# Moving vector-engine work between slots of a batch, and empty steps ahead of its loop, in the second layer of an audio tower

**Trace summary.** How to read it: one execution, slowest core, us unless ns; L and a number is a source line. 1 busy time by engine, 2 the same in 40 slices (tenths; PEclk the granted TensorE clock), 3 DMA queues, 4 the chain that set the end, 5 groups by cost and what they waited for, 6 DMA issues and landing times. The chain is left out here.

```text
span 2872.9 us, 61983 instructions
## 1 busy us (share of the span) xinstructions
PE 2457.7 (86%) x17032; PEld 1571.2 (55%) x17033; DVE 2026.1 (71%) x5677; ACT 1410.4 (49%) x2864; POOL 1300.9 (45%) x2065
## 2 busy tenths in 40 slices
PE   4699999999999958999700289999999999999998
PEld 3577888888788735776500024444444444444444
DVE  4778888888888733333268478877777877777883
ACT  3334444443444313444323157666666666666764
POOL 1356666566666634666667223333333223333321
PEclk9899999999999978999955589999999999999999
DMA  3233232323323325555388222222222222222220
GB/s 124 82 118 82 74 89 71 86 74 80 84 74 88 68 81 122 134 132 137 103 256 270 62 64 77 76 68 72 76 70 73 69 74 73 72 76 68 76 56 18
DMA packets 338969, 262.10 MB, mean 91 GB/s; under 512 B 166848, under 2 KB 300000, under 8 KB 338720
## 3 DMA queue, kind: packets, MB, share of 16 engines
q1 hardware_dynamic: 312736, 219.75, 28.8%
q0 software_dynamic: 26112, 41.13, 4.4%
HBM read 105.46 MB, written 123.83 MB: 80 GB/s over the span
## 5 line engine op out<-in xcount | busy, mean ns | idle before, releaser
L2107 ACT ACTIVATE big<-ps,cst 128x384 int32<-128x384 f32 x1152 | 604.8, 577 | 240.2 <-PE ps L1918 237.8
L2215 DVE TENSOR_REDUCE negmax<-ps 128x1 f32<-128x384 f32 x1152 | 582.1, 547 | 178.5 <-PE ps L1896 131.0
L340 PE MATMUL ps<-ffx,wa_hi 128*128 128x384 f16 x1152 | 378.1, 329 | 8.3 <-DVE h L1148 6.0
L1932 PE MATMUL ps<-big 128*32 128x384 f32 x2304 | 253.8, 513 | 0.4 <-ACT big L2107 0.4
L914 ACT ACTIVATE silu<-ps 128x384 f32<-128x384 f32 x192 | 94.3, 491 | 254.3 <-PE ps L340 254.0
L778 PE MATMUL ps<-wdown,gu 128*128 128x192 f32 x1152 | 203.7, 328 | 1.8 <-DVE pos_odd L1119 1.1
L1439 DVE TENSOR_TENSOR gu<-ps,stacks 128x512 f32<-128x512 f32 x56 | 58.8, 1050 | 199.7 <-PE ps L1316 199.7
L340 PEld LDWEIGHTS ps<-ffx,wa_hi 128*128 128x128 f16 x1152 | 112.4, 98 | 146.3 <-issue 81.6
L778 PEld LDWEIGHTS ps<-wdown,gu 128*128 128x128 f32 x1152 | 189.8, 191 | 2.4 <-issue 1.2
L340 PE MATMUL ps<-ffx,wa_lo 128*128 128x384 f16 x576 | 188.5, 327 | 0.0
L340 PE MATMUL ps<-ffx,wb_hi 128*128 128x384 f16 x576 | 188.3, 327 | 0.0
(11 more groups left out here) (360 smaller groups left out, 6263.8 us busy)
## 6 DMA issues: line engine op xcount, KB each, us to landing
big<-routed_y_scratch SPq DMA_DIRECT2D x32, 576.0 KB, 4.9
h_scratch<-h SPq DMA_DIRECT2D x48, 288.0 KB, 4.3
h2r<-h_scratch SPq DMA_DIRECT2D x32, 288.0 KB, 4.2
base_scratch<-h SPq DMA_DIRECT2D x32, 288.0 KB
big<-base_scratch SPq DMA_DIRECT2D x32, 288.0 KB, 3.1
h_even<-h_scratch SPq DMA_DIRECT2D x32, 288.0 KB, 2.7
parts_scratch<-decay SPq DMA_DIRECT2D x96, 96.0 KB, 1.8
parts_scratch<-qk_min SPq DMA_DIRECT2D x192, 48.0 KB, 2.0
```

The lines of the kernel that those rows point to most:

```text
L340: last = nc.tensor.matmul(out_, w, a, start=i == 0, stop=i == len(terms) - 1)
L1932: last = nc.tensor.matmul(ct[k * 32:k * 32 + 32], v1[par_][m][:, at:at + 2 * DH], pT[(4 * s + k) % 12].bitcast(F32), start=m == 0, stop=m ...
L2107: nc.scalar.activation(pT[n % 12], T[n % 2], ACT.Relu, scale=LOG2E * BITS, bias=cst[:, K_QSC:K_QSC + 1]).then_inc(p_ready.sem, 1)
L2215: nc.vector.tensor_reduce(negmax[:, s % NT, h % 2, h // 2:h // 2 + 1], S[n % 2], AX.X, ALU.max, negate=True).then_inc(max_ready.sem, 1)
```

**Old kernel.**

- median of 3 runs: 2874.94 us (2873.68 to 2875.36)
- the profiled execution: 2874.73 us, its span 2872.9 us
- granted TensorE clock, mean: 0.935
- TensorE busy: 2457.7 us, 86%
- vector engine busy: 2026.1 us, 71%
- ScalarE busy: 1410.4 us, 49%
- GpSimd busy: 1300.9 us, 45%

**Computes.**

```python
def fake_quant_sym8(x):                      # x = layernorm(h)
    scale = jnp.maximum(jnp.max(jnp.abs(x)) / 127.0, 1e-08)
    q = jnp.clip(jnp.round(x / scale), -128.0, 127.0) * scale
    return x + jax.lax.stop_gradient(q - x)

def integer_approx_softmax(x):
    z = x * LOG2E
    z = z - jnp.max(z, axis=-1, keepdims=True)
    zi = jnp.floor(z)
    zf = z - zi
    p = jnp.exp2(zi) * (1.0 + zf)
    return p / jnp.sum(p, axis=-1, keepdims=True)

xq = fake_quant_sym8(x)
Q = (xq @ Wq + bq).reshape(B, N, H, D).transpose(0, 2, 1, 3)   # K and V alike; 12 heads of 16
logits = jnp.einsum('bhnd,bhmd->bhnm', Q, K)
ctx = jnp.einsum('bhnm,bhmd->bhnd', integer_approx_softmax(logits), V)
h = h + ctx.transpose(0, 2, 1, 3).reshape(B, N, H * D) @ Wo + bo
h = h + gelu(layernorm(h) @ in_weight.T + in_bias) @ out_weight
```

**Patch.** Three things change in the second layer. (1) The vector engine's parts go to other slots: the four quantising passes of batch b + 3 from (s, k) = (5, 3), (6, 1), (7, 3), (8, 1) to (1, 1), (2, 1), (5, 1), (8, 1); the first context's inverse, product and transpose from (3, 3), (4, 1), (4, 3) to (5, 1), (5, 3), (6, 1); the layer-norm statistics of the first two tiles run as soon as those tiles are there, at (2, 3), and only the third tile's at (3, 1), with one more step of the semaphore. (2) GpSimd copies the kept statistics one batch further ahead, at the end of its step. (3) Ahead of all else in the vector engine's part of the layer stand 24 empty steps, each an increment of a semaphore that nobody waits for.

```diff
--- before.py
+++ after.py
@@ -141,6 +141,11 @@
         def stand(eng):
 
             eng.sem_inc(passed, 1)
+
+        def fill(eng, n):
+
+            for _ in range(n):
+                stand(eng)
 
         def live(b):
 
@@ -1632,7 +1637,7 @@
         res_landed = sig("res_landed", 16)
         hbo_ready = sig("hbo_ready", base=1)
         h4_ready = sig("h4_ready", 2, base=2)
-        ln4_stat = sig("ln4_stat", 2)
+        ln4_stat = sig("ln4_stat", 3)
         ln4_rstd = sig("ln4_rstd", 2)
         xn4_ready = sig("xn4_ready")
         xn4T_psum = sig("xn4T_psum", 2)
@@ -1810,7 +1815,7 @@
                     pool.wait_ge(cx_split.sem, cx_split.nth(b, 2 * j + 1))
                     nc.gpsimd.tensor_tensor(cx16[:, :, DH:2 * DH], c32, cx16[:, :, 0:DH], ALU.subtract).then_inc(cx_split.sem, 1)
 
-                def step(b, attn, nxt, n2, n3, f):
+                def step(b, attn, nxt, n2, n4, f):
                     if attn:
                         maxima_parts(b, 1)
                     if f is not None:
@@ -1826,12 +1831,12 @@
                         deviation(f)
                     if attn:
                         split_context(b, 0)
-                    if n3:
-                        statistics(b + 3)
                     if nxt:
                         maxima_parts(b + 1, 0)
                     if attn:
                         split_context(b, 1)
+                    if n4:
+                        statistics(b + 4)
 
                 nc.gpsimd.partition_all_reduce(allmax[:], absmax[:, 0:1], P, RMAX).then_inc(allmax_ready.sem, 1)
                 statistics(0)
@@ -1847,11 +1852,12 @@
                 for i in range(3):
                     split(1, i)
                 maxima_parts(0, 0)
+                statistics(3)
                 step(0, True, True, True, True, None)
-                with pool.Fori(1, B - 3) as b:
+                with pool.Fori(1, B - 4) as b:
                     step(b, True, True, True, True, b - 1)
-                for b in range(B - 3, B + 1):
-                    step(b, b < B, b + 1 < B, b + 2 < B, b + 3 < B, b - 1)
+                for b in range(B - 4, B + 1):
+                    step(b, b < B, b + 1 < B, b + 2 < B, b + 4 < B, b - 1)
 
             @block.tensor
             def _(pe):
@@ -2244,12 +2250,14 @@
                     nc.vector.tensor_tensor(h4[par_][:, t0:t1, :], Q[q][:, 0:(t1 - t0) * D].rearrange("p (t d) -> p t d", d=D),
                                             hbo[:, t0:t1, :], ALU.add).then_inc(h4_ready.sem, 1)
 
-                def norm_statistics(f, par_):
-                    dve.wait_ge(h4_ready.sem, h4_ready.nth(f))
-                    for t in range(NT):
+                def norm_statistics(f, par_, c):
+                    dve.wait_ge(h4_ready.sem, h4_ready.nth(f, c + 1))
+                    for t in range(2 * c, min(2 * c + 2, NT)):
                         last = nc.vector.bn_stats(st[:, t, :], h4[par_][:, t, :])
                     last.then_inc(ln4_stat.sem, 1)
-                    dve.wait_ge(ln4_stat.sem, ln4_stat.nth(f, 1))
+                    if c == 0:
+                        return
+                    dve.wait_ge(ln4_stat.sem, ln4_stat.nth(f, 2))
                     stand(dve)
                     for t in range(NT):
                         last = nc.vector.bn_aggr(mv[:, t, :], st[:, t, :])
@@ -2274,6 +2282,8 @@
                     if t == 0:
                         dve.wait_ge(out_stored.sem, out_stored.before(e))
                     nc.vector.tensor_tensor(ho[:, t, :], Q[q][:, 0:D], h4[par_][:, t, :], ALU.add).then_inc(ho_ready.sem, 1)
+
+                QUANT = [(1, 1), (2, 1), (5, 1), (8, 1)]
 
                 def step(b, par_, first, attn, nxt, n3, f, e):
                     q0, q1 = par_, 1 - par_
@@ -2291,46 +2301,40 @@
                                 turn_context(f, 2, False)
                             if k == 3 and s == 2 and f is not None:
                                 add_attention(f, 1 - par_, 0, q0)
+                                norm_statistics(f, 1 - par_, 0)
                             if k == 1 and s == 3 and f is not None:
                                 add_attention(f, 1 - par_, 1, q1)
-                                norm_statistics(f, 1 - par_)
-                            if k == 3 and s == 3:
-                                if attn:
-                                    context_inverse(b, par_, 0, first)
-                                if e is not None:
-                                    add_ffn(e, par_, 1, q0)
-                            if k == 1 and s == 4:
-                                if attn:
-                                    context(b, 0, first)
-                                if nxt:
-                                    scale_values(b + 1, 1 - par_, 0, q1)
+                                norm_statistics(f, 1 - par_, 1)
+                            if k == 3 and s == 3 and e is not None:
+                                add_ffn(e, par_, 1, q0)
+                            if k == 1 and s == 4 and nxt:
+                                scale_values(b + 1, 1 - par_, 0, q1)
                             if k == 3 and s == 4:
-                                if attn:
-                                    turn_context(b, 0, first)
                                 if f is not None:
                                     normalise(f, 1 - par_)
                                 if e is not None:
                                     add_ffn(e, par_, 2, q0)
                                 if nxt:
                                     scale_values(b + 1, 1 - par_, 1, q1)
+                            if k == 1 and s == 5 and attn:
+                                context_inverse(b, par_, 0, first)
                             if k == 3 and s == 5:
                                 if f is not None:
                                     split_low(f, q0)
-                                if n3:
-                                    quantise(b + 3, 0)
-                            if k == 1 and s == 6 and n3:
-                                quantise(b + 3, 1)
+                                if attn:
+                                    context(b, 0, first)
+                            if k == 1 and s == 6 and attn:
+                                turn_context(b, 0, first)
                             if k == 3 and s == 6 and attn:
                                 context_inverse(b, par_, 1, first)
                             if k == 1 and s == 7 and attn:
                                 context(b, 1, first)
                             if k == 3 and s == 7 and attn:
                                 turn_context(b, 1, first)
-                            if k == 3 and s == 7 and n3:
-                                quantise(b + 3, 2)
-                            if k == 1 and s == 8 and n3:
-                                quantise(b + 3, 3)
-
+                            if n3 and (s, k) in QUANT:
+                                quantise(b + 3, QUANT.index((s, k)))
+
+                fill(dve, 24)
                 dve.wait_ge(allmax_ready.sem, allmax_ready.nth(0))
                 nc.vector.tensor_scalar(qscale[:], allmax[:], 1.0 / 127.0, 1e-8, ALU.mult, ALU.max).then_inc(qscale_ready.sem, 1)
                 dve.wait_ge(qscale_ready.sem, qscale_ready.nth(0, 1))
```

**Forecast.** TensorE was taken to bound the second layer, busy 804.33 of 850 us. The sum was 2874.9 - 44 (stall) - 3 (moves) + 2 (empty steps) = 2830 us, 8 times in 10 within 2814 to 2872.

**After the run.** Change in run time: -0.67%.

The changed kernel takes 2853.66 us (median of four runs, 2852.06 to 2856.38) against 2874.31 us before: ratio 0.9933, 95% interval 0.9916 to 0.995. It is faster by 0.7%, 20.7 us, where 45 us had been forecast (2874.9 to 2830).

What follows compares the result with a forecast made beforehand.

Steps and rivals of the forecast that it cites:

- That the stall at the loop's jump depends on where the code lies: Vector engine's two-batch loop, second layer: the 3.71 us stall depends on code placement and mostly goes, about 7 in 10.
- That the stall costs 3.66 us a time, 44 us in all: Jump back of the vector engine's loop: 39.56 us with it against 35.90 without; 12 x 3.66 = 44 us saved.
- The empty steps' own cost: The 24 empty steps in the vector engine's program: under 2 us, entered as + 2 us in the sum.
- That the moves gain 0 to 0.3 us a batch, some 3 us in all: Moved passes and first context fill early holes of the vector engine and relieve the middle: some 3 us over the layer.
- The way to slower: Stall stays, early passes delay maxima and third context 0.5 us a batch: 16 us, giving 2891 us; slower with 0.09.

**Why the prediction was half right: the stall went, but the moves were no gain.**

**The main cause.** The kernel went from 2874.3 to 2853.7 us. These 20.7 us are a saving of about 39 us less a loss of about 17 us; the last 1.2 us are what the time of before differs by between two sets of runs (2874.3 and 2875.6 us). The saving is the empty steps': added alone to the kernel before they gave 2836.5 us instead of 2875.6 us. The loss is the moves': without the empty steps they gave 2894.3 us. And the loss has one seat, the first context: put back in its old slots, with all else as changed, the kernel took 2825.7 us instead of 2853.7 us.

**That the stall at the loop's jump depends on where the code lies.** This step held. The prediction had read 12 stalls of 3.71 us on the vector engine, at the place of the jump, with no releaser ("issue"), and held it likely that 24 empty steps take them away. They are gone in each of the six kernels with the steps and there in both without. The instruction queue has 33 packets instead of 93, five fewer a jump on average, so the stall of 3.7 us went with a fetch of some 40 KB of code. The Trainium skill's page "Runtime: NRT & Kernel Launch", section "Instruction fetch mechanics", says that an engine's code comes in blocks of 16 KiB, of which only two are held, and that a taken branch to a target outside them has to fetch before it goes on. By that rule a loop can fit into what is held at one place and not at another. The packets agree in that code is fetched at the jumps at one place and not at the other; the 40 KB are about two and a half such blocks. Where the boundary lies wasn't measured: only 0 and 24 steps were run.

**That the stall costs 3.66 us a time, 44 us in all.** Slightly too much. The steps alone gave 39 us, with the moves in both 2894.3 - 2853.7 = 41 us. The prediction took 35.90 us, read from one batch without a jump, from the 39.56 us of the batch with it. But batches of 35.9 and 36.1 us take turns even where there is no stall, and the jump falls into the longer kind: 39.56 - 36.12 = 3.44 us a time, 12 x 3.44 = 41 us. The stall multiplied was also one of the longer ones: all 12 together are 42.5 us of standing still, less than the 44 us put down for them. The empty steps' own cost had been put at up to 2 us without a row; no run separates it, and with 39 us measured beside a sum of 41 it is lost in the scatter of the runs.

**That the moves gain 0 to 0.3 us a batch, some 3 us in all.** This step failed. They cost 17 to 19 us, 0.5 to 0.6 us a batch. The prediction looked at which engine is full (TensorE, 95% of the loop's time) and where the vector engine has holes, and took a move into holes for harmless. It didn't follow a moved part to whoever waits for it next. The first context's product releases GpSimd, whose program has the context's split ahead of the maxima's parts for the next batch. Before, the split was long done and GpSimd had the parts ready 2.4 us before TensorE came for them. After, GpSimd stood waiting for the product for 9.69 us. In the last 1.6 us of that the maxima lay ready. Then it had 1.0 us of split and 1.7 us of parts to do, so the parts began 2.7 us behind the last maximum instead of 0.2 us, and TensorE waited 0.72 us in each batch. Two kernels show that it is this order: with the maxima's parts ahead of the split on GpSimd, and the context's transpose two slots later, the time was 2832.7 us; with nothing changed but the product ahead of two subtractions on the vector engine it was 2838.8 us. Both against 2853.7 us. In the steady part of the layer the proof is closer: twenty batches took 729.5 us in the changed kernel, 713.9 and 716.5 us in these two, and 713.5 us with the context in its old slots.

**What the moves bring.** The idea that holes early in the batch are worth filling was right for the quantising passes. With the first context in its old slots, all other moves together made the kernel 2836.5 - 2825.7 = 10.9 us faster than the empty steps alone; with only the passes put back, and the context late, it was 14.8 us slower than the changed kernel. Whether the early layer-norm statistics and GpSimd's earlier copies have a share in the 10.9 us wasn't tried.

**The way to slower.** As the strongest way to a slower kernel the prediction named early passes that hold up maxima and the third context, by 0.5 us a batch. It wasn't that: the early passes are a gain. It was the first context, moved later.

**What to carry to other kernels.**

A gap with no releaser that comes once per turn of a long loop is worth an experiment with empty steps ahead of it; the instruction queue's packets, before and after, say whether code was fetched. When a part is moved in a hand-placed pipeline, follow its result into the program order of the engine that takes it: a part that comes later holds back everything behind its consumer, also work that doesn't need it. Compare when that other work is ready with when it is fetched; if the slack is less than the delay, reorder the consumer too. Here the delay was 2.5 us, against a slack of 2.4 us in the kernel before and 1.7 us in the changed one with its consumer reordered. And split a change of several parts before judging it: this one held a gain of 39 us, one of about 11 and a loss of 28.

**What was not expected of the hardware.**

The first quantising pass, three instructions on the vector engine, took 0.96 us in its old slot in the kernel before and 1.91 us in the new one, while GpSimd ran a subtraction and a cast over it:

```profile
2208.40 0.91 POOL L1779 TENSOR_TENSOR decay<-silu,decay 128x384 f16<-128x384 f32 x1
2208.46 1.91 DVE L2193 TENSOR_SCALAR xn<-h_even,mvq,rstdq 128x192 f32<-128x192 f32 x3
2209.26 0.37 POOL L1814 CAST cx<-qd 128x192 f16<-128x192 f32 x1
```

The Trainium skill's page "SBUF — State Buffer", section "SBUF: two separate sides", says that the vector engine in one of its faster modes and GpSimd take a shared pair of ports for a whole instruction, the other one waiting. The rows agree in that the pass lasts 0.95 us longer, about as long as GpSimd's 0.91 us subtraction; whether these instructions ran in such a mode, no row shows. The start of the layer in the same execution gives the pass without that work beside it. There GpSimd stands idle for 26.10 us, and the same three instructions take 0.95 us:

```profile
1638.97 0.95 DVE L2193 TENSOR_SCALAR xn<-h_even,mvq,rstdq 128x192 f32<-128x192 f32 x3
...
1652.39 0.32 POOL L1788 TENSOR_SCALAR nmf<-negmax 128x24 f32<-128x24 f32 x1 [26.10 <-DVE negmax L2221]
```

The long pass isn't why the moves lost time: the fastest kernel of this study, 2825.7 us, has it too.
